# Six full pages taken as the first expert tiles, and the first routing batch spread over four slots

## The diff under test

- `KNOWN` is 13, the tiles routed by the first two batches. With 13 tiles placed at least `EARLY` = 6 of the pages are full, whatever the routing. VectorE works out which pages have no room left, puts six of them first in an order of pages (`page_row`), and works out their experts from the first two batches alone. The other 17 (`LATE`) pages follow.
- SyncE reads the row of each page into a register and loads the six pages after the scatters of 13 tiles, the other 17 after the last three. TensorE and ScalarE wait for the second table of experts (`expert_ready`, 2) ahead of tile 6; VectorE works it out within the expert stage. The six matmuls on idle data ahead of the expert stage are gone; one is put in each of the last two slots.
- VectorE's placing is split in `new_pages` and `rows_of`, and the first batch's steps move: choosing to slot 13, new pages to slot 14, rows to slot 15, carrying on to slot 16.
- In slot 18 TensorE ranks the middle batch, then transposes and attends first; GpSimd's five scatters of that batch all stand behind the root of slot 18. Its scatters of the first batch are two in slot 15 and six in slot 16.
- The exponentials of the logits are one activation for each batch, with the sum on VectorE.

```diff
+KNOWN = BATCHES[NB - 2][1]
+EARLY = -(-(KNOWN * P - E * (P - 1)) // P)
+LATE = FT - EARLY
...
-            sp.wait_ge(scattered, NT * 16)
-            for j in range(FT):
-                sp.dma_start(xs[j][:, :], pages[j * P:(j + 1) * P, :]).then_inc(xs_in[j], 16)
+            for n, (lo, hi, tiles) in enumerate(((0, EARLY, KNOWN), (EARLY, FT, NT - KNOWN))):
+                sp.wait_ge(order_ready, n + 1)
+                sp.wait_ge(scattered[n], tiles * 16)
+                for j in range(lo, hi):
+                    row = sp.value_load(page_row_i[0:1, j:j + 1], min_val=0, max_val=(FT - 1) * P)
+                    sp.dma_start(xs[j][:, :], pages[bass.ds(row, P), :]).then_inc(xs_in[j], 16)
...
             def slot(a, p, q, r, w, c):
-                if r and not q:
-
-                    pe.wait_ge(bt_copied, r.index * 2)
-                    keep_warm(1, ps_bt[:, 0:BANK])
+                last = r and not q
+                if last:
+                    pe.wait_ge(sd_ready, NT)
+                    rank(1)
+                    transpose_scores(r)
+                    attend(r)
...
+                if w and not r or c and not w:
+                    keep_warm(1, ps_bt[:, 0:BANK])
...
+                if y and y.index == 1:
+                    pe.wait_ge(placed, NB)
...
+                if h and h.index == EARLY:
+                    pe.wait_ge(expert_ready, 2)
...
-            pe.wait_ge(r2_ready, NT)
             rank(NB - 1)
-            pe.wait_ge(placed, NB)
-            keep_warm(6, ps_s[:, :])
             pe.wait_ge(expert_ready, 1)
...
-                for t in range(lo, hi):
-                    ex = nc.scalar.activation(lg_exp[:, t, :], logits[:, t, :], ACT.Exp, bias=lg_nmax[:, t:t + 1],
-                                              accum_out=lg_sum[:, t:t + 1])
-                ex.then_inc(lsum_ready, 1)
+                nc.scalar.activation(lg_exp[:, lo:hi, :], lg_dif[:, lo:hi, :], ACT.Exp).then_inc(lgexp_ready, 1)
...
+                elif r:
+                    dve.wait_ge(rank_ready, 2)
+                    new_pages(1, ps_rank[1])
+                    rows_of(1)
+                    normalise2(Tile((w.index - 1) // 2, (w.index - 1) % 2))
+                    sums_inverted(w)
+                    attended(w)
+                    carry_on(1)
+                    second_sum(w)
+                    second_moments(w)
+                    add_router_bias(c)
+                    pages_with_room()
+                    normalise2(w)
+                elif w:
+                    sums_inverted(w)
+                    attended(w)
+                    full_pages()
+                    second_sum(w)
+                    second_moments(w)
+                    add_router_bias(c)
+                    other_pages()
+                    normalise2(w)
...
+                if h and h.index == 1:
+                    experts_at(1, EARLY, FT, NB)
...
-                    if w and w.index < NT - 1:
+                    if w:
                         root2(w)
-                    scatter_slot(c)
-                    if w and w.index == NT - 1:
-                        root2(w)
-                    if c and c.index == BATCHES[NB - 2][1]:
-                        pool.wait_ge(placed, NB - 1)
-                        pool.wait_ge(gated, NB - 1)
-                        for t in range(LATE[0], LATE[1]):
+                    if p:
+                        for t in range(4, BATCHES[0][1]):
                             scatter(t)
-                    if c and c.index == BATCHES[NB - 2][1] + 1:
-                        for t in range(LATE[1], LATE[2]):
-                            scatter(t)
-
-            LATE = (BATCHES[NB - 2][0], BATCHES[NB - 2][0] + 3, BATCHES[NB - 2][1])
+                if r and not q:
+                    for t in range(*BATCHES[1]):
+                        scatter(t)
```

More of the change, by code:

```diff
@@ L172, in decoder_kernel @@
         prior = sb("prior", [P, NB, E], BF16)
-        rank_sb = [sb(f"rank_sb{n}", [P, (hi - lo + 1) * E]) for n, (lo, hi) in enumerate(BATCHES[:-1])]
+        rank_sb = sb("rank_sb", [P, (BATCHES[0][1] + 1) * E])
         filled = sb("filled", [P, NB + 1, E])
@@ L185, in decoder_kernel @@
         place_i = sb("place_i", [P, NT], U32)
-        past = sb("past", [P, FT, NB * E])
+        last_end = sb("last_end", [P, E])
+        no_room = sb("no_room", [P, E])
+        room_end = sb("room_end", [P, E])
+        lower_e = sb("lower_e", [P, E, E])
+        lower = sb("lower", [P, E])
+        skip_at = sb("skip_at", [P, E])
+        skips_e = sb("skips_e", [P, EARLY, E])
+        skips = sb("skips", [P, EARLY])
+        gaps = sb("gaps", [P, EARLY])
+        taken_e = sb("taken_e", [P, LATE, EARLY])
+        taken = sb("taken", [P, LATE])
+        page_row = sb("page_row", [P, FT])
+        page_row_i = sb("page_row_i", [P, FT], I32)
+        past = [sb(f"past{n}", [P, count, batches * E]) for n, (count, batches) in
+                enumerate(((EARLY, NB - 1), (LATE, NB)))]
         past_i = sb("past_i", [P, FT], I32)
@@ L251, in decoder_kernel @@
         blanked = sem("blanked")
-        scattered = sem("scattered")
+        scattered = [sem(f"scattered{n}") for n in range(2)]
+        order_ready = sem("order_ready")
         expert_ready = sem("expert_ready")
@@ L428, in rank @@
                     pe.wait_ge(state_ready, b)
[L429 to L430 removed]
+                into, total = ps_rank[b][:, 0:n * E], ps_rank[b][:, n * E:(n + 1) * E]
                 hot = chosen[:, :, :].rearrange("p t e -> p (t e)")
@@ L455, in transpose_scores, with attend @@
                         mm.then_inc(bt_ready, 1)
-            def slot(a, p, q, r, w, c):
-                ranked = [b for b in range(NB - 1) if c and c.index == BATCHES[b][1]]
-                if r and not q:
-                    pe.wait_ge(bt_copied, r.index * 2)
-                    keep_warm(1, ps_bt[:, 0:BANK])
+            def attend(r):
+                pe.wait_ge(v_copied, r.done)
+                if r.index == NT - 4:
+                    pe.wait_ge(s_scaled, NT)
+                if r.index == NT - 3:
+                    pe.wait_ge(r1_ready, NT)
+                if r.index >= NT - 2:
+                    pe.wait_ge(r2_ready, r.index - 1)
+                for g in range(OCT):
+                    pe.wait_ge(bt_copied, r.index * 2 + (1 + g))
+                    for n in range(2):
+                        for j in range(CG):
+                            h = g * CG + j
+                            nc.tensor.matmul(ps_ov(r)[j * 32:(j + 1) * 32, n * S:(n + 1) * S],
+                                             vz[r.place][:, n * CG + j, g * 2 * PD:(g + 1) * 2 * PD],
+                                             pbt[:, h * P + n * S:h * P + (n + 1) * S],
+                                             start=(g == 0 and n == 0), stop=False,
+                                             tile_position=(0, j * 32))
+                    for j in range(CG):
+                        h = g * CG + j
+                        mm = nc.tensor.matmul(ps_os(r)[j * 32:(j + 1) * 32, :], own_keys[:, g, :],
+                                              pbt[:, h * P:(h + 1) * P], start=False, stop=(g == OCT - 1),
+                                              tile_position=(0, j * 32))
+                mm.then_inc(bo_ready, 1)
+            def slot(a, p, q, r, w, c):
+                last = r and not q
[4 more added lines that the diff above has]
+                    attend(r)
                 if a:
@@ L513, in slot @@
                         wait_before(pe, log_copied, c)
+                    if c and c.index == BATCHES[0][1] + 1:
+                        pe.wait_ge(rank_copied, 1)
                     for n in range(2):
@@ L519, in slot @@
                     mm.then_inc(v_ready, 1)
[L520 to L524, removed]
                 if w:
@@ L546, in slot @@
                     mm.then_inc(q_ready, 1)
+                if c and c.index == BATCHES[0][1]:
+                    rank(0)
                 if c:
@@ L561, in slot @@
                     mm.then_inc(o_ready, 1)
[L562 to L586, removed]
+                if r and q:
+                    attend(r)
+                if w and not r or c and not w:
+                    keep_warm(1, ps_bt[:, 0:BANK])
             def expert_slot(x, h, y, done):
@@ L660, in values, with exponentials @@
                 cp.then_inc(v_copied, 1)
+            def exponentials(r):
+                for n in range(2):
+                    act.wait_ge(bt_ready, r.index * 2 + (1 + n))
+                    if n == 0:
+                        wait_before(act, bo_ready, r)
+                    nc.scalar.activation(pbt[:, n * BANK:(n + 1) * BANK], ps_bt[:, n * BANK:(n + 1) * BANK],
+                                         ACT.Exp).then_inc(bt_copied, 1)
             def slot(a, p, q, r, w, c):
@@ L668, in slot @@
                                          accum_out=p_sum[:, :]).then_inc(p_ready, 1)
[L669 to L674, removed]
```

(131 more changed lines are left out.)

63 lines of the change are left out of this document (25 added, 38 removed).

## What the kernel has to compute

```python
x = layernorm(x + attn(x, k, v))                  # 512 keys, one head
x = layernorm(x + xattn(x, ctx, ctx, mask, ...))  # 16 heads of 8, rope
# feed-forward part with top-1 routing
logits = x @ router_W + router_b                  # 8 experts
probs = softmax(logits)
gates = one_hot(argmax(probs)) * probs
h = relu(x @ W1[e] + b1[e])                       # for each expert e
y = h @ W2[e] + b2[e]
x = layernorm(x + sum_e gates[e] * y[e])
```

## The kernel as it stood

| what | value |
|---|---|
| time, median of 3 runs | 237.88 us (237.64 to 238.15) |
| the profiled execution: time, span | 236.82 us, 235.0 us |
| mean granted clock of TensorE | 0.943 |
| busy: PE, PEld, DVE, ACT, POOL | 202.2, 149.4, 173.7, 120.3, 89.7 us |

### One profiled run, no edit

How to read it: one execution, slowest core, us unless ns; L and a number is a source line. 1 busy time by engine, 2 the same in 40 slices (tenths; PEclk the granted TensorE clock), 3 DMA queues, 4 the chain that set the end, 5 groups by cost and what they waited for, 6 DMA issues and landing times. The chain is left out here.

```text
span 235.0 us, 6711 instructions
## 1 busy us (share of the span) xinstructions
PE 202.2 (86%) x2209; PEld 149.4 (64%) x2209; DVE 173.7 (74%) x558; ACT 120.3 (51%) x360; POOL 89.7 (38%) x161
## 2 busy tenths in 40 slices
PE   6898899999999999999995999892297999999940
PEld 1364478568667568668664686471144999999930
DVE  0176697897888697888968998886631699999960
ACT  2224455455465355465382553560404688888720
POOL 1024432343252243252243563656450044455551
PEclk9999999999999999999997999996569899999995
DMA  4832777774399211211211010000114521111000
GB/s 140 257 105 68 194 217 216 216 202 127 82 202 151 70 40 61 87 46 41 85 53 39 20 42 0 27 25 23 35 34 101 119 57 33 34 36 32 31 17 0
DMA packets 25809, 19.79 MB, mean 84 GB/s; under 512 B 6679, under 2 KB 20764, under 8 KB 25776
## 3 DMA queue, kind: packets, MB, share of 16 engines
q1 hardware_dynamic: 24528, 17.25, 28.8%
q0 software_dynamic: 1248, 2.12, 2.8%
HBM read 15.70 MB, written 4.10 MB: 84 GB/s over the span
## 5 line engine op out<-in xcount | busy, mean ns | idle before, releaser
L1127 POOL DMA_INDIRECT out<-res,xs x23 | 22.4, 972 | 32.4 <-DVE res L1044 30.9
L1059 POOL TENSOR_SCALAR ve<-mv 128x1 f32<-128x1 f32 x32 | 6.2, 194 | 67.0 <-DVE mv L821 38.6
L803 DVE TENSOR_REDUCE sc_max<-ps_sc 128x16 f32<-128x1024 f32 x16 | 19.6, 1223 | 13.6 <-PE ps_sc L413 13.6
L667 ACT ACTIVATE p_sb<-s_sb,s_nmax 128x512 f32<-128x512 f32 x16 | 11.5, 721 | 31.7 <-DVE s_nmax L780 31.7
L709 ACT ACTIVATE kbd<-qkt,cst 128x128 f32<-128x128 f32 x64 | 20.4, 389 | 9.3 <-POOL qkt L1107 9.2
L613 PE MATMUL ps_sc<-w_sb,ht_sb 128*128 x184 | 25.0, 280 | 0.2 <-issue 0.2
L413 PE MATMUL ps_sc<-kbd,qkt 32*64 32x256 f32 x256 | 21.1, 398 | 4.1 <-ACT kbd L709 2.1
L613 PEld LDWEIGHTS ps_sc<-w_sb,ht_sb 128*128 128x128 f32 x184 | 23.1, 197 | 0.4 <-issue 0.4
L696 ACT ACTIVATE pbt<-ps_bt 128x512 f32<-128x512 f32 x32 | 17.4, 595 | 8.4 <-PE ps_bt L451 8.4
L1009 DVE TENSOR_SCALAR ht_sb<-ps_bt,near 128x128 f32<-128x128 f32 x46 | 13.9, 344 | 9.7 <-PE ps_bt L602 8.6
L466 PE MATMUL ps_s<-kt_sb,xt 128*128 128x512 f32 x32 | 18.6, 665 | 1.7 <-DMA scale_bc<-in_x_scale 1.7
(11 more groups left out here) (169 smaller groups left out, 483.1 us busy)
## 6 DMA issues: line engine op xcount, KB each, us to landing
scale_bc<-in_x_scale SPq DMA_DIRECT2D x32, 128.0 KB, 3.1
near_sb<-in_w SPq DMA_DIRECT2D x8, 256.0 KB, 3.2
w_sb<-in_w SPq DMA_DIRECT2D x8, 256.0 KB, 4.1
pages<-blank SPq DMA_DIRECT2D x1, 1495.0 KB, 12.0
xs<-pages SPq DMA_DIRECT2D x23, 65.0 KB, 2.1
xt<-in_x_t SPq DMA_DIRECT2D x16, 64.0 KB, 2.2
xk<-in_x_tok SPq DMA_DIRECT2D x16, 64.0 KB, 2.6
ct<-in_ctx_t SPq DMA_DIRECT2D x16, 64.0 KB, 1.9
```

What stands on the lines that cost most here:

```text
L803: nc.vector.tensor_reduce(sc_max[:, :], ps_sc[:, :].rearrange("p (h k) -> p h k", k=S), AX.X, ALU.max).then_inc(scmax_ready, 1)
L1127: pool.indirect_dma_start(out, bass.IndirectOffsetOnAxis(xs[done.index][:, D:D + 1].bitcast(U32), 0), res[done.place][:, :], None, bounds_ ...
```

## A guess before measuring

It took a chain of small VectorE, GpSimd and TensorE steps to bound the last pipeline slots, then TensorE the expert stage at 1.90 us a tile. 6.8 - 1.7 + 1 = 6.1 us gave 231.8 us, range 228.8 to 235.2.

## On the chip

Change in run time: -2.6%.

| | before | changed |
|---|---|---|
| median of the runs | 237.76 us (236.70 to 238.15, 4 runs) | 230.88 us (230.44 to 231.74, 4 runs) |
| ratio to the kernel before | 1 | 0.9736, 95% interval 0.9677 to 0.9794 |
| the profiled execution: time, span | 236.82 us, 235.0 us | 231.74 us, 229.9 us |
| mean granted clock of TensorE | 0.943 | 0.926 |

The account below looks back on a forecast made before the run.

Parts of the forecast that it names:

- Start of the expert stage: the first product 6.8 us earlier: Hand-over to expert tiles: first second-layer product near 176.5 instead of 183.30, needing only pages read back early; 6.8 us earlier.
- I add 2.6 us: GpSimd, last tile's root: all five middle-batch scatters stand ahead of it, not three, so last batch's routing comes 2.6 us later.
- About 1.4 us taken back, because the middle batch's bookkeeping is done earlier: Last batch's routing: the middle batch's bookkeeping now comes earlier, offsetting about 1.4 us of the added delay.
- What still holds the first product is the last batch's own routing, because VectorE does it before its first expert tile: Expert-stage start: VectorE routes the last batch first, placing it near 173 to 174 instead of 170.87; first product near 176.5.
- The late pages hardly stall, as six tiles give 11.4 us of work from the first product: Expert stage: late pages in near 182, while six tiles at 1.90 us give 11.4 us of work from 176.5.
- Given back: 1 us of low clock and 0.7 us for the second table: Expert stage: without warm-up matmuls first tiles run at low clock, about 1 us; second expert table on VectorE, about 0.7 us.
- About 1 us gained in the pipeline: Attention pipeline: routing steps in VectorE's gaps and one idle matmul off the path, about 1 us together.
- The hand-over: From pipeline to expert tiles: first product 6.8 us earlier, less 1.7 us given back to low clock and second table.

## Afterwards

### Why the prediction came out at the right time by steps that partly missed

The forecast was 231.8 us, the kernel took 230.9 us, 0.9736 of the time before. The main cause of the gain has two parts. One slot of the attention pipeline, in which TensorE stood idle for 2.80 us and then ran 3.5 us at half its clock, fell from 12.21 to 8.60 us, because the first batch's routing no longer lies in one piece at the end of a slot; with that spreading kept and the eight small activations of before put back, the slot still took 8.59 us. And the expert tiles start before the last batch is scattered. With the early pages held back until all scatters had landed and all else kept, the kernel took 241.3 us, 1.0185 of the time before: without them the change would have been a loss in spite of the shorter pipeline, because they first pay for a last batch that is 6.8 us later.

- **Start of the expert stage: the first product 6.8 us earlier.** Mis-sized; it was 2.3 us, counted from the last tile's first residual sum. The term that failed is "I add 2.6 us" for two more scatters ahead of the last tile's root, its inverse deviation on GpSimd; with it the last batch was to be placed 2 to 3 us later, and it was placed 6.8 us later. The last root came 6.4 us later: the two scatters are 2.6 of it, and 3.8 come from the first scatter itself. GpSimd works in order, and the five scatters were put behind the root of tile 14, whose input VectorE delivers only after the placing and the bookkeeping that were moved ahead of it. GpSimd idles 4.74 us there. With two of the five scatters put into that gap the first product came 2.0 us earlier and the time fell from 229.4 to 227.9 us on one chip, by medians whose intervals overlap.
- **About 1.4 us taken back, because the middle batch's bookkeeping is done earlier.** Wrong. In the kernel before those steps ran while TensorE and ScalarE made the last logits (scaled tile at 165.40, logits at 167.28, 1.88 us); after, the same stretch takes 1.87 us. Work beside a chain gives nothing back when it leaves. From the last root to the last placing step it even grew from 6.15 to 6.58 us, with an idle matmul pair of 1.91 us ahead of the last ranking on TensorE.
- **What still holds the first product is the last batch's own routing, because VectorE does it before its first expert tile.** Half of it, and not by way of VectorE, which was done with the last batch at 175.57 and then waited 1.22 us for TensorE. TensorE ranks the last batch ahead of its first transpose, and its first layers then ran at the low clock (0.85 against 0.45 us for four matmuls). The early pages are the other half. With three scatters ahead of the last root and two behind, the last routing was 2.1 to 3.2 us sooner, by which profile of the changed kernel it is set beside, and TensorE then waited 2.94 us for the early pages; the first product came no earlier, and the ratio stayed (0.9751 against 0.9735). Two chains end together, and both run through the five scatters.
- **The late pages hardly stall, as six tiles give 11.4 us of work from the first product.** They did not stall, but the margin was luck: 5.9 us were forecast (pages in at 182, work until 187.9), and 0.85 us were there. The seventh tile (tile 6) is transposed two tiles ahead of its product, only 6.7 us after the first product (178.36 to 185.10), and its page, issued at 182.45, was in at about 184.25.
- **Given back: 1 us of low clock and 0.7 us for the second table.** Too much. From the first product to the end it is 51.5 us against 51.9 before, so nothing shows there. But the first transpose of an expert tile came 3.2 us earlier and the first product only 2.3: between the two lie the first layers of two tiles, and all of them run at the low clock now. From the first transpose to the end it is 229.9 - 173.13 = 56.8 us against 235.0 - 178.82 = 56.2 before, so about 0.6 us in all was given back, and it is already taken off in the 2.3 us. The expert stage of the kernel before met the low clock too (its first product took 1.49 us), in spite of its idle matmuls.
- **About 1 us gained in the pipeline.** Mis-sized; it was 3.5 us. The step took the spreading for the filling of gaps of VectorE and did not look for where VectorE's placing was itself the wait. The kernel before with one activation for the exponentials in place of eight, and nothing else, was 0.9937 of its time, with the long slot and the next 1.3 us shorter together. The spreading alone gives all of it: with eight activations put back, the long slot stays at 8.59 us.

The hand-over was overestimated by 2.4 us (5.1 forecast, 2.7 found), the pipeline underestimated by 2.5 us. That the two cancelled is luck, and so the sum held.

The eight small activations each have a per-partition bias. For such a one the Trainium skill ("ScalarE: Activation LUTs", What ACT_TABLE_LOAD costs) gives about 280 ns and 0.833 ns more for each element, an estimate of 287 ns for 8 elements; the trace agrees with 286 ns, and has 187 ns more for each read of the accumulator. The granted clock was 0.50 to 0.52 or 1.00 in the stretches shown here; the Trainium skill ("TensorE: Matmul & The Clock Gate", What's actually happening) names two states, 1.2 and 2.4 GHz, and the traces agree.

What stays open: how much of the gain in the long slot is the clock and how much the shorter wait was not separated. Whether eight activations in the changed kernel are faster than one (0.9658 against 0.9735) lies within the intervals; the stretch from the last tile's residual sum to the end differs by 0.2 us between the two in one pair of traces (89.6 and 89.8 us), and by 1.2 us between two traces of the same kernel. What a version without the idle matmuls ahead of the last ranking would take was not tried.

### What to carry to other kernels

Work put at the end of a pipeline slot on one engine delays the head of the next slot on all others; find it by comparing the lengths of successive slots, and cut it up between steps where the engine waits anyway. Where an in-order engine carries long transfers and short steps of a chain, look at what the transfers are queued behind as well as at what is queued behind them. When two chains end at one point, as here the early pages and the last batch's routing, an experiment that frees one alone brings no time; free what both share. Two traces of one kernel can differ by more than the effect that is looked for, so set a trace beside one that agrees with it up to the edit.

### What the runs showed of the hardware that was not expected

- Eight activations of 8 values with accumulated sums took 2.37 us on ScalarE (286 and 187 ns each, partly overlapped); one over all 64 values took 0.24 us.
- The same kernel with the same 1.42 us gap on TensorE had its clock fall within 2 us of the gap in one execution and about 9.5 us later in another, and the low stretch was about 7 us long in one and 3.4 us in the other. In the kernel before with one activation, a gap of 1.22 us was followed by a full clock (0.33 us for the next matmul), and one of 0.96 us, 9.6 us on, by the low one (0.47 us); which of the two gaps the fall goes with is not shown.
- Page loads whose row comes from a register were issued 1.1 us apart by SyncE, once 1.45 us (six in 6.26 us), those with fixed rows 0.5 us apart (seven in 3.17 us). Against 1.90 us for an expert tile neither matters, but at the head of the chain it does: from the start of the last scatter needed to the first page load it took 3.3 to 3.7 us with rows from registers, and 2.3 to 2.5 us with fixed rows. That is about 1 us on one of the two chains that hold the first product.
